# Splitting the context into f16 parts before its transpose, and moving copies from VectorE to ScalarE

### What is the reference?

```python
x = x + xattn(layernorm(x), ctx, mask, Wq, Wk, Wv, Wo)
x = x + retention(layernorm(x), w_qkvff, w_gated, ...)
x = x + ffn(layernorm(x), W1, b1, W2, b2)

# xattn, 16 heads of 16
q, k, v = x @ Wq, context @ Wk, context @ Wv
scores = einsum('bhid,bhjd->bhij', q, k) * scale
attn = softmax(where(mask, scores, -max))
return einsum('bhij,bhjd->bhid', attn, v) @ Wo
# ffn
h = gelu(x @ ternary(W1).T + b1)
return h @ ternary(W2).T + b2
```

### What was edited?

The context is no longer transposed as f32. ScalarE makes its f16 high part from the f32 rows as they arrive, GpSimd subtracts for the low part, TensorE transposes both as six f16 blocks, and ScalarE evicts them in one copy of 768 columns. The weights of keys and values take three blocks of rows in place of two, to go with the new layout. The copies T2 (queries and keys of the retention, transposed), OT (attention output, transposed) and the f16 copies of the hidden layer go from VectorE to ScalarE. All steps are written out, and some buffers share memory.

```diff
-ACT_PLAN = {6: [("y_squares", 2), ("XT", -1)], 7: [("Q", -1)], 10: [("squares_sum", 1)],
+ACT_PLAN = {0: [("T2", 2)], 6: [("y_squares", 2), ("XT", -1)], 7: [("Q", -1)], 8: [("OT", 1)], 10: [("squares_sum", 1)],
...
-DVE_PLAN = {0: [("Hb", 3), ("T2", 2)], 3: [("O2", 3), ("q_stats", -1)], 4: [("ST", 2)], 5: [("q_norm", -1), ("Y", 2)],
-            6: [("y_variance", 2)], 7: [("Q", -1)], 8: [("OT", 1)], 9: [("WO", 1), ("y_norm", 2)], 10: [("norm", 1), ("YT", 2), ("rms_norm", 1)],
+DVE_PLAN = {3: [("O2", 3), ("q_stats", -1)], 4: [("ST", 2)], 5: [("q_norm", -1), ("Y", 2)],
+            6: [("y_variance", 2)], 7: [("Q", -1)], 9: [("WO", 1), ("y_norm", 2)], 10: [("norm", 1), ("YT", 2), ("rms_norm", 1)],
...
-            14: [("QK", 1)], 15: [("G", 1)], 16: [("T3", 2)], 17: [("gate", 1)], 19: [("Ha", 2)]}
+            14: [("QK", 1)], 15: [("G", 1)], 16: [("T3", 2)], 17: [("gate", 1)]}
...
 def run_steps(engine, step):
 
-    for t in range(3):
-        step(t)
-    with engine.Fori(3, T - 1) as t:
-        step(t, True)
-    for t in range(T - 1, T + 3):
+    for t in range(T + 3):
         step(t)
...
             def context_transposed(t, b):
-                n = 4 * t + b
-                pe.wait_ge(sem(f"ctx_in{b}"), 32 * (t + 1))
-                need(pe, sem("hi_done"), n)
-                need(pe, sem("lo_done"), 2 * n)
+                n, par = 4 * t + b, b % 2
+                pe.wait_ge(sem("hi_done"), n + 1)
+                pe.wait_ge(sem("lo_done"), n + 1)
+                need(pe, sem("ct_ready"), n)
...
                 for j in range(2):
-                    nc.tensor.transpose(p_ct[:, P * j:P * j + P], ctx_s[:, b, j, 0:P], ident[:, :])
-                for j in range(2):
-                    last = nc.tensor.transpose(p_ct[:, 256 + P * j:256 + P * j + P], ctx_s[:, b, j, P:], ident[:, :])
+                    for k in range(3):
+                        at = 384 * j + P * k
+                        last = nc.tensor.transpose(p_ct16[:, at:at + P], c_16[:, par, j, P * k:P * k + P], ident16[:, :])
                 last.then_inc(sem("ct_done"), 1)
...
             def context_high(t, b):
                 n, par = 4 * t + b, b % 2
+                act.wait_ge(sem(f"ctx_in{b}"), 16 * (t + 1))
+                need(act, sem("ct_done"), n - 1)
+                copy(c_16[:, par, :, 0:CC], ctx_s[:, b, :, :]).then_inc(sem("hi_done"), 1)
+
+            def context_taken(t, b):
+                n, par = 4 * t + b, b % 2
                 act.wait_ge(sem("ct_done"), n + 1)
                 need(act, sem("v_done"), n - 1)
-                copy(c_hi[:, par, :, :], p_ct[:, :].rearrange("p (j n) -> p j n", j=4)).then_inc(sem("hi_done"), 1)
+                copy(c_t[:, par, :, :, :].rearrange("p j k n -> p (j k n)"), p_ct16[:, 0:768]
+                     ).then_inc(sem("ct_ready"), 1)
...
             def hidden(u, bank, first):
...
+                act.wait_ge(sem("h_g_ready"), 8 * u + first + 4)
+                if first == 0:
+                    need(act, sem("o2_done"), u)
+                copy(h_hi[:, first:first + 4, :], h_g[:, first:first + 4, :]).then_inc(sem("h_hi_ready"), 1)
...
                     if part == 4 and next2:
-                        context_high(*next2)
+                        context_taken(*next2)
+                    if part == 4 and next3:
+                        context_high(*next3)
...
-            def context_low(t, b):
-                n, par = 4 * t + b, b % 2
-                dve.wait_ge(sem("hi_done"), n + 1)
-                need(dve, sem("v_done"), n - 1)
-                v.tensor_tensor(c_lo[:, par, :, :], p_ct[:, 0:256].rearrange("p (j n) -> p j n", j=2),
-                                c_hi[:, par, 0:2, :], ALU.subtract).then_inc(sem("lo_done"), 1)
-                v.tensor_tensor(c_hi[64:P, par, 2:4, :], p_ct[64:P, 256:512].rearrange("p (j n) -> p j n", j=2),
-                                c_hi[64:P, par, 2:4, :], ALU.subtract).then_inc(sem("lo_done"), 1)
...
+            def context_low(t, b):
+                n, par = 4 * t + b, b % 2
+                pool.wait_ge(sem("hi_done"), n + 1)
+                g_.tensor_tensor(c_16[:, par, :, CC:], ctx_s[:, b, :, :], c_16[:, par, :, 0:CC], ALU.subtract
+                                 ).then_inc(sem("lo_done"), 1)
...
+                    if part == 4 and next3:
+                        context_low(*next3)
```

More of the change, by code:

```diff
@@ L173, in block_kernel @@
         wq = sb("wq", [P, 2, C])
-        wkv32 = sb("wkv32", [P, 4, C])
-        wkv_hi = sb("wkv_hi", [P, 4, C], F16)
-        wkv_lo = sb("wkv_lo", [P, 4, C], F16)
+        prob_raw = sb("prob_raw", [P, 2 * G * M])
+        prob = prob_raw[:, :].rearrange("p (q g n) -> p q g n", q=2, g=G)
+        wkv32 = prob_raw[:, 0:6 * C].rearrange("p (k n) -> p k n", k=6)
+        wkv_hi = sb("wkv_hi", [P, 6, C], F16)
+        wkv_lo = sb("wkv_lo", [P, 6, C], F16)
         wo = sb("wo", [P, 2, C])
@@ L230, in block_kernel @@
         qbd_lo = sb("qbd_lo", [P, 2, TB, A, S], F16)
-        ctx_s = sb("ctx_s", [P, TB, 2, CC + KR])
+        ctx_s = sb("ctx_s", [P, TB, 2, CC])
         mask_u8 = sb("mask_u8", [B, M], U8)
@@ L234, in block_kernel @@
         mask_b = sb("mask_b", [P, TB, M], BF16)
-        c_hi = sb("c_hi", [P, 2, 4, P], F16)
-        c_lo = sb("c_lo", [P, 2, 2, P], F16)
+        c_16 = sb("c_16", [P, 2, 2, 2 * CC], F16)
+        c_t = sb("c_t", [P, 2, 2, 3, P], F16)
         k_hi = sb("k_hi", [P, 2, 2, M], F16)
@@ L241, in block_kernel @@
         neg_max = sb("neg_max", [P, G])
-        prob = sb("prob", [P, 2, G, M])
         sums = sb("sums", [P, TB, G])
@@ L302, in block_kernel @@
         f_rstd = sb("f_rstd", [P, 1])
-        f_xn = sb("f_xn", [P, C])
+        f_xn = qkvff_n[:, 2, :]
         f_hi = sb("f_hi", [P, 2, P], F16)
@@ L308, in block_kernel @@
         h_lo = w1_t[:, 4:8, :].rearrange("p k (i n) -> p (k i) n", i=2)
-        x2b = sb("x2b", [P, C])
-        y_out = sb("y_out", [P, C])
+        x2b = qkvff_n[:, 1, :]
+        y_out = qkvff_n[:, 0, :]
         p_ct = ps("p_ct", [P, 512])
@@ L318, in block_kernel @@
         p_r = ps("p_r", [P, 1024])
+        p_ct16 = p_ct.bitcast(F16)
         r0, r1 = p_r[:, 0:512], p_r[:, 512:1024]
@@ L333, in load_kv_weights @@
             engine.dma_start(wkv32[0:64, i + 1, :], d[w][P:CC, :]).then_inc(sem(f"{w}_in"), 16)
-            engine.dma_start(wkv32[64:P, i + 1, :], d[w][P:CC, :]).then_inc(sem(f"{w}_in"), 16)
+            engine.dma_start(wkv32[64:P, i + 1, :], d[w][0:64, :]).then_inc(sem(f"{w}_in"), 16)
+            engine.dma_start(wkv32[:, i + 2, :], d[w][64:CC, :]).then_inc(sem(f"{w}_in"), 16)
         def bank_of(job):
@@ L352, in load_context @@
                 n = 4 * t + b
[L353 to L356, removed]
+                need(sp, sem("lo_done"), n - 3)
+                sp.dma_start(ctx_s[:, b, :, :], d["ctx"][n, 0:MF, :].rearrange("(j p) c -> p j c", p=P)
+                             ).then_inc(sem(f"ctx_in{b}"), 16)
             def load_mask(t, b):
@@ L370, in _ @@
             load_context(0, 0)
-            load_kv_weights(sp, "wv", 2)
+            load_kv_weights(sp, "wv", 3)
             sp.dma_start(last_n[:, :], d["ctx"][:, MF, :]).then_inc(sem("last_in"), 16)
@@ L459, in context_transposed @@
             def context_transposed(t, b):
-                n = 4 * t + b
-                pe.wait_ge(sem(f"ctx_in{b}"), 32 * (t + 1))
-                need(pe, sem("hi_done"), n)
-                need(pe, sem("lo_done"), 2 * n)
+                n, par = 4 * t + b, b % 2
+                pe.wait_ge(sem("hi_done"), n + 1)
+                pe.wait_ge(sem("lo_done"), n + 1)
+                need(pe, sem("ct_ready"), n)
+                if n == 0:
+                    pe.wait_ge(sem("ident16_ready"), 1)
                 for j in range(2):
-                    nc.tensor.transpose(p_ct[:, P * j:P * j + P], ctx_s[:, b, j, 0:P], ident[:, :])
-                for j in range(2):
-                    last = nc.tensor.transpose(p_ct[:, 256 + P * j:256 + P * j + P], ctx_s[:, b, j, P:], ident[:, :])
+                    for k in range(3):
+                        at = 384 * j + P * k
+                        last = nc.tensor.transpose(p_ct16[:, at:at + P], c_16[:, par, j, P * k:P * k + P], ident16[:, :])
                 last.then_inc(sem("ct_done"), 1)
@@ L471, in keys @@
                 n, par = 4 * t + b, b % 2
-                pe.wait_ge(sem("hi_done"), n + 1)
-                pe.wait_ge(sem("lo_done"), 2 * n + 2)
-                if isinstance(t, int) and n == 0:
+                pe.wait_ge(sem("ct_ready"), n + 1)
+                if n == 0:
                     pe.wait_ge(sem("wkv_split"), 2)
@@ L479, in keys @@
                     c = slice(P * m, P * m + P)
[L480 to L484, removed]
+                    mm(o, wkv_hi[:, 0, c], c_t[:, par, :, 0, :], start=True, stop=False)
+                    mm(o, wkv_lo[:, 0, c], c_t[:, par, :, 0, :], start=False, stop=False)
```

(47 more changed lines are left out.)

### Where does the old version spend its time?

How to read it: one execution, slowest core, us unless ns; L and a number is a source line. 1 busy time by engine, 2 the same in 40 slices (tenths; PEclk the granted TensorE clock), 3 DMA queues, 4 the chain that set the end, 5 groups by cost and what they waited for, 6 DMA issues and landing times.

```text
span 428.8 us, 12436 instructions
## 1 busy us (share of the span) xinstructions
PE 345.6 (81%) x4084; PEld 270.2 (63%) x4084; DVE 307.8 (72%) x918; ACT 230.7 (54%) x602; POOL 214.6 (50%) x366
## 2 busy tenths in 40 slices
PE   2988779878898889898989898989898887575545
PEld 1656557656676777676767676867676666354424
DVE  2347997887889698969896988698969894543421
ACT  2248747548554955495558555855586558013102
POOL 2040393446275637564755475556554546336432
PEclk9969889989899999999999999999999999679967
DMA  6297491112111211121112111211100000000000
GB/s 175 71 316 177 101 207 35 33 32 57 33 32 33 57 33 34 44 57 31 31 43 55 31 31 43 55 31 31 43 19 15 14 2 2 14 0 2 15 0 13
DMA packets 41734, 21.90 MB, mean 51 GB/s; under 512 B 21376, under 2 KB 40800, under 8 KB 41696
## 3 DMA queue, kind: packets, MB, share of 16 engines
q1 hardware_dynamic: 41392, 21.15, 19.3%
q10 hardware_dynamic: 304, 0.26, 0.2%
HBM read 20.30 MB, written 1.10 MB: 50 GB/s over the span
## 4 chain that ended last, share of the span: by engine, by line
PE 31%; DVE 20%; issue 19%; ACT 18%; POOL 9%; DMA 1%; DVEq 1%; ACTq 1%; POOLq 1%; SPq 0%
ACT w_n L907 4%; DVE o_raw L1091 3%; ACT prob L871 3%; DVE k_lo L1037 3%; ACT p_hi L847 3%; ACT L871 2%; PE p_kv L492 2%; PE p_pt L523 2%; POOL qbd_hi L1431 2%; DVE p_lo L1037 1%; PE p_r L704 1%; POOL qbd_lo L1431 1%; PE p_r L628 1%; DVE st L1209 1%; PE p_r L714 1%
## 5 line engine op out<-in xcount | busy, mean ns | idle before, releaser
L871 ACT ACTIVATE prob<-sm,neg_max 128x257 f32<-128x257 f32 x128 | 63.8, 506 | 0.1
L1037 DVE SCALAR_TENSOR_TENSOR p_lo<-p_pt,p_hi 128x512 f16<-128x512 f32 x64 | 44.0, 688 | 22.0 <-ACT p_hi L847 21.6
L847 ACT ACTIVATE p_hi<-p_pt 128x512 f16<-128x512 f32 x64 | 38.1, 595 | 35.4 <-PE p_pt L523 35.3
L1069 DVE CUSTOM_DVE_ANT_0 sm<-p_s,mask_b 128x257 f32<-128x257 f32 x128 | 48.9, 420 | 0.8 <-PE p_s L510 0.5
L523 PE MATMUL p_pt<-ident,prob 128*128 128x128 f32 x256 | 39.7, 278 | 1.4 <-DVE p_lo L1037 1.1
L847 ACT ACTIVATE v_s<-p_kv 128x512 f16<-128x512 f32 x32 | 19.3, 602 | 27.9 <-PE p_kv L496 27.9
L540 PE MATMUL p_o<-v_s,p_hi 128*128 128x64 f16 x256 | 30.5, 197 | 1.4 <-DVE p_lo L1037 1.2
L523 PEld LDWEIGHTS p_pt<-ident,prob 128*128 128x128 f32 x256 | 28.7, 142 | 3.7 <-issue 2.1
L541 PE MATMUL p_o<-v_s,p_hi 128*128 128x64 f16 x256 | 30.2, 196 | 0.0
L542 PE MATMUL p_o<-v_s,p_lo 128*128 128x64 f16 x256 | 30.2, 196 | 0.0
L1415 POOL TENSOR_TENSOR o_sum<-o_raw,last_pv 128x128 f32<-128x128 f32 x16 | 7.3, 455 | 45.5 <-DVE o_raw L1091 36.0
(11 more groups left out here) (222 smaller groups left out, 1212.0 us busy)
## 6 DMA issues: line engine op xcount, KB each, us to landing
ctx_s<-in_ctx SPq DMA_DIRECT2D x32, 192.0 KB, 2.8
mask_b<-mask_dram SPq DMA_DIRECT2D x32, 64.2 KB, 3.1
ctx_s<-in_ctx SPq DMA_DIRECT2D x32, 64.0 KB, 2.8
w_n<-in_w SPq DMA_DIRECT2D x2, 1024.0 KB, 9.2
qkvff_n<-in_qkvff SPq DMA_DIRECT2D x1, 1280.0 KB, 6.2
xq<-in_x SPq DMA_DIRECT2D x8, 128.0 KB, 2.8
xr<-in_x SPq DMA_DIRECT2D x8, 128.0 KB, 3.0
out<-y_out SPq DMA_DIRECT2D x8, 128.0 KB, 2.7
```

The source lines that it names most:

```text
L847: return nc.scalar.activation(o, i, ACT.Copy, scale=scale)
L871: nc.scalar.activation(prob[:, par, g, :], sm[:, g, :], ACT.Exp, bias=neg_max[:, g:g + 1], scale=-1.0, accum_out=sums[:, b, g:g + 1]).then ...
L1037: return v.scalar_tensor_tensor(out=o, in0=x, scalar=scale, in1=high, op0=ALU.mult, op1=ALU.subtract)
L1069: v.tensor_tensor_reduce(sm[:, g, :], p_s[half][:, 0:M], mask_b[:, b, :], -(HD ** -0.5), HUGE, ALU.add, ALU.min, neg_max[:, g:g + 1]).then ...
```

### How fast was the old version?

| | |
|---|---|
| the profiled execution's own time | 430.6 us |
| its span in the profile | 428.8 us |
| TensorE busy | 345.6 us (81%) |
| VectorE busy | 307.8 us (72%) |
| ScalarE busy | 230.7 us (54%) |
| GpSimd busy | 214.6 us (50%) |
| the same four from 214 to 256 us (42 us in the loop) | 37.16, 35.07, 26.27, 25.01 us |
| granted TensorE clock in that stretch | 1.00 |
| the chain that ended last, by engine | PE 31%, VectorE 20%, issue 19%, ScalarE 18%, GpSimd 9% |

### Did it help?

New time over old: 1.0991, so slower.

The changed kernel takes 473.04 us (four runs, 468.5 to 473.2) against 429.31 us: 1.0991 times the time before, 95% interval 1.0925 to 1.1058. That is 43.7 us slower.

The account below looks back on a forecast made before the run. It took steady steps as bound by a chain crossing all engines, 43.46 us each. About 2 us a step over seven steps, less some 5 us in the first two, with the loop's ends, made 9 us more: 438 us, between 418 and 451.

Parts of the forecast that it names:

- ScalarE's gapless stretch: Gelu of slot 17 to first eviction of slot 1: two hidden copies, T2 and the dearer context add 2.5 us a step.
- none of VectorE's work lies on the chain: Steady steps: some 5.7 us leaves VectorE per step (context splits, hidden copies, T2, OT), none of it on the chain.
- The rival of the forecast: VectorE's in-order queue, not ScalarE's, sets the pace: 1.5 us less over seven steps, 419 us; any faster result 0.37.
- 0.9 us for slot 9: GpSimd's subtraction of 384 columns, ahead of the query blocks in the chain, estimated at 0.9 us.
- I count on about 2 us a step: Loss expected per step over seven steps, set below the 3.4 us at most.
- 3.4 us at most: Upper limit per steady step: 2.5 us in ScalarE's stretch plus 0.9 us for GpSimd's subtraction in slot 9.
- Less some 5 us in the first two steps: First two steps, where VectorE is fuller: some 5 us taken off the loss.
- The loop: Writing it out saves little: x2 of slot 11 to the table load takes 17.74 us written out, 17.79 us looped.

### Why the prediction had the sign and not the size

The main cause of the 43.7 us: copies and waits were put into the in-order lists of ScalarE and GpSimd at places where the step's chain passes. With GpSimd's subtraction moved two slots later in its list and T2, OT and the hidden copies back on VectorE, and all else of the change kept, the kernel took 434.7 us against 473.0 us, and its steps went from 47.9 back to 42.96 us. The first edit alone gave back 20.3 us, the second alone 28.2 us. Together they give 38.3 us and not 48.5 us: part of the loss, falls of TensorE's clock among it, comes only while both are in. "The written-out kernel" below is the kernel before with its loop written out and nothing else changed; it took 425.1 us, with steps of 42.84 us.

- **ScalarE's gapless stretch: right, with its size.** The forecast was that the two hidden copies, T2 and the dearer context would lengthen ScalarE's work from the Gelu of slot 17 to the eviction of slot 1 by 2.5 us. The trace after shows 2.43 us (7.73 to 10.16 us). With the copies alone moved, the stretch grew by 1.8 us, the step by 1.8 us, and the kernel from 425.1 to 441.7 us.
- **That none of VectorE's work lies on the chain: right for the copies, not for the splits of the context.** With the copies alone moved, VectorE had less to do in every step and the step still grew by all that ScalarE took. The rival of the forecast, VectorE's list setting the pace and 419 us, falls with it. The splits are absent from the looped kernel's chain between 150 and 350 us, but some 1.0 us of them stands in the chain of every step of the written-out kernel. With the copies back on VectorE and the subtraction moved later, ScalarE's stretch was still 0.6 us longer by the dearer context, and the step only 0.1 us: 0.5 us came back elsewhere in the step. The Trainium skill, in Perfetto Trace Analysis, section Optimizing Scalar/DVE Operations, says that where VectorE is saturated, moving work to ScalarE or even GpSimd may make sense. Here VectorE was 72% busy, and the copies that were moved off it cost 16.6 us, so the runs show a case to which that advice does not apply.
- **GpSimd's subtraction: priced as work, not as a wait.** The forecast took 0.9 us for slot 9, and the instruction takes 0.93 us. But it stood in a list that is served in order and waited for a copy of ScalarE that came later still. GpSimd sat idle for 80.5 us over the kernel, up to 7.6 us at a time, and with it all that stood behind: 1.5 us instead of 0.9 us in slot 9 of a steady step. Not all of this idle time was lost time; moving the subtraction gave back 20.3 us.
- **"I count on about 2 us a step": the step that failed.** From 3.4 us at most the forecast went down to 2 us, on no row. The steps grew by 4.4 us (43.5 to 47.9 us). Against the written-out kernel's 42.84 us the copies alone add 1.8 us to a step and the early split of the context (ahead of its transpose) alone 1.3 us: 3.1 us, near the 3.4 us that had been worked out. The other 1.4 to 2.6 us in steps of 47.3 and 48.5 us go with falls of TensorE's clock (granted 0.96 and 0.93 in place of 1.00), which the forecast did not have. Additions that lie on the chain are to be counted in full, and then what they set off. Counted in full over seven steps, and with nothing taken off for the first two, the forecast's own sum would have come to 453 us; the clock and the loss at the start are what it still lacks.
- **"Less some 5 us in the first two steps": wrong in sign.** 10.8 us were lost up to the first `y_rstd`, a GpSimd instruction in slot 7 of every step from the third on. With the subtraction later in GpSimd's list 7.8 us of that came back: in the first step GpSimd had waited 7.6 us for ScalarE's copy, with the ternary comparison behind it. A further 3.2 us are lost at the very start and stay with both edits undone: the first queries (ScalarE's copy `q_hi`) come at 23.0 to 23.3 us in all kernels with the early split, where the written-out kernel had them at 19.9 us.
- **The loop: the comparison left out what matters.** The forecast compared slots 11 to 19 of a written-out and a looped step, 17.74 and 17.79 us, and concluded that writing out saves little. Written out alone, the kernel took 425.1 us against 429.7 us, and a step 42.84 us against 43.5 us. In the profile 0.57 us of this lie between slots 1 and 11, which the comparison left out: 22.80 us from ScalarE's eviction of slot 1 to the x2 of slot 11 (190.58 to 213.38 us), and 23.37 us in the looped step (193.13 to 216.50 us).

The start can be read from the chain of the kernel after (start us, us):

```profile
5.90 3.25 DMA ctx_s<-in_ctx
...
9.60 1.48 ACT wkv_hi L846
11.09 1.77 DVE wkv_lo L1064
```

ScalarE's list now has the copy of the second context ahead of the weights, and that context is issued behind ten other transfers of its queue, landing at 9.15 us; then the weights' split has six blocks in place of four (`wkv_lo` 1.77 us, before 1.24 us). That this order is what costs the 3.2 us was read from the chain and not tried.

What stays open: with the copies back and the subtraction later the kernel is 9.6 us over the written-out kernel. In the one profiled execution the spans differ by 6.8 us (431.0 against 424.2 us); 3.6 us of it lie ahead of the first `y_rstd` and 1.8 us in one step with a fall of the clock, and the remainder was not taken apart. Why the clock fell behind some waits and not behind others of the same length stays open too. Which of T2 and the hidden copies costs more was not tried either.

### What carries over to other kernels?

Before moving work from the fullest engine to an emptier one, look at what the other engine does at that slot: the same kind of copy cost its whole length in a stretch without gaps and nothing in a slot where the engine waits. In an in-order list a wait is paid by everything behind it, so put an instruction that depends on another engine where its input has long been there; two slots made 20.3 us here, with the same work. If a change makes TensorE wait longer at one place, add the chance that its clock falls; one fall cost 1.0 to 1.7 us of a step here. And read the chain in the form in which the kernel will run: VectorE's splits were off the chain of the looped kernel and on that of the written-out one.

### What did the runs show of the hardware?

With TensorE's clock two losses cost more than their sum: the copies alone cost 16.6 us and the early split alone 19.7 us, both together 47.9 us, and the steps with both are 1.4 to 2.6 us longer than the sum of the parts. In the kernel before the granted clock was 1.00 in the steps from 119 to 336 us. After the change it fell to the lower level, 1.2 GHz, once or twice a step: at 261 us after 3 us in which TensorE was busy for 0.04 us, and at 238 us after 4 us in which it was busy for 1.66 us and its longest wait was 1.64 us. Behind the fall at 238 us the two transposes of `xn` took 0.66 us; before they took 0.41 us. A wait did not always bring a fall: with the subtraction moved later, TensorE waited 3.18 us for T2 in every step, and behind that wait the granted clock was 1.00 in one step and 0.67 in the next; with the copies alone moved, the wait was 1.81 us and the clock stayed at 1.00. The Trainium skill, in TensorE: Matmul & The Clock Gate, section HAM oscillation — how this bites in real kernels, describes matmuls that are cut by waits and start at the slower clock each time; the trace agrees, with waits for other engines in the place of transfers, and with the copies back on VectorE a step with one fall took 45.8 us where the two ahead of it, with the same work, took 44.1 and 44.2 us.
